# Attention on eight cores: head rows laid out as eight dims by eight rows, filled by transfers on chip

## The edit

The row of head h, dim d, slot n moves from a block of slots (3 + 8n + d) to a grid: partition 8d + 2 + n of its side, so each slot is every eighth partition and holds all heads. Every slot of a half is one transfer from the parts' tile to `qs` or `kb`; the scratch tensors in HBM, `fetch`, `select` and the 0/1 tables are gone. Matmuls of scores contract over 64 partitions. The maxima's rows are partition 0 of every 16: three of a side's four hold the cuts and the fourth is zero. For batches 0 to 7 one transpose of all cuts is copied to `stage` and brought into `qs` by two transfers; the last batch adds its maxima by matmuls with a row of ones. Part of the late normalisation and of the making of `qm` changes engine, input loads change order, the warm-up matmuls are 14, 3 and 10 where they were 22 and 2, five score units are preceded by 2 or 3 of them, and all order strings are new.

```diff
-DIRECT = (0, 1, 2, 3, 4, 5, 6, 7, 8,)
+DIRECT = (NB - 1,)
-SEL_QUADS = 2
-FETCHES = [[range(2, 4)], [range(0, 1), range(1, 4)]]
+STEP = HD
+FIRST_SLOT = STEP - SLOTS
+CUTS = PARTS + 1
-WARM_UPS = (22, 2)
+WARM_UPS = (14, 3, 10)
 PE_TEXT = (
-    "x m0 m1 k0 k1 q0 q1 m2 m3 c0 c1 c2 m4 r0 v0 m5 m6 s0 c3 m7 m8 c4 s1 v1 s2 m9 m10 c5 r1 r2 m11 p0.0 s3 t0 r3 m12 s4 m13 s5 m14 f0 s6 m15 f1 m16 s7 m17 "
+    "m0 x m1 m2 q0 q1 k0 k1 r0 m3 m4 v0 m5 m6 s0.0 m7 v1 r1 m8 m9 m10 r2 s1.0 m11 s2.0 m12 m13 s3.0 p0.0 m14 r3 s4.0 m15 m16 s5.0 s6.3 m17 m18 s7.0 m19 "
...
-        def k_out_rows(half, a):
-            n = len(range(*K_SLOTS[a].indices(SLOTS)))
-            return k_slots[half][:, K_SLOTS[a], :], kparts[:, half, a].rearrange("p (o t) -> p o t", o=1).to_broadcast([P, n, HALF])
...
+        def k_rows(half, n):
+            return kb[FIRST_SLOT + n:P:STEP, half].rearrange("r j t -> r (j t)"), kparts[:, half, K_PART[n]]
+
+        def q_rows(half, n):
+            return qs[FIRST_SLOT + n:P:STEP, half].rearrange("r j t -> r (j t)"), qparts[:, half, Q_PART[n]]
+
+        def stack_wait(engine, half):
+            engine.wait_ge(q_in[half], 16 * SLOTS)
+            for h in range(half + 1):
+                engine.wait_ge(k_in[h], 16 * SLOTS)
+            engine.wait_ge(rows_set, 16)
...
             def load_rows(sp, b):
+                g, half, xs = BATCHES[b]
+                at = queries(b, xs[0]).start
                 sp.wait_ge(staged[b], 1)
-                for c in range(SIDES):
-                    for e in range(2):
-                        sp.dma_start(row_places(b, c)[:, e, :], stage[PARTS * n * c:PARTS * n * (c + 1), b, e * QB:(e + 1) * QB]).then_inc(rows_in[b], 16)
+                for e in range(2):
+                    sp.dma_start(qs[0:P:2 * STEP, half, 2 * g + e, at:at + len(xs) * QB],
+                                 stage[0:SIDES * CUTS * len(xs), b, e * QB:(e + 1) * QB]).then_inc(rows_in[b], 16)
...
+            sp.wait_ge(kb_zeroed, 1)
+            sp.dma_start(kb[0:P:2 * STEP].rearrange("r h j t -> r h (j t)"),
+                         ones_in[0:1].rearrange("r (h t) -> r h t", h=1).to_broadcast([SIDES * CUTS, 2, PAIRS * HALF])).then_inc(rows_set, 16)
+            sp.wait_ge(qs_zeroed, 1)
...
             def send_k(half, a):
                 sp.wait_ge((k_part0, k_part1, k_part2)[a], half + 1)
-                sp.dma_start(*k_out_rows(half, a)).then_inc(k_sent[half], 16)
+                for n in range(SLOTS):
+                    if K_PART[n] == a:
+                        sp.dma_start(*k_rows(half, n)).then_inc(k_in[half], 16)
...
             send_q(0, 0)
             send_q(0, 1)
+            send_q(0, 2)
             send_k(0, 0)
-            send_q(0, 2)
             send_k(0, 1)
             send_k(0, 2)
+            load_rows(sp, 0)
+            send_q(1, 0)
             send_k(1, 0)
...
-            fetch(0, 0)
-            fetch(1, 0)
+            load_rows(sp, 1)
             load_tables()
-            fetch(1, 1)
+            load_rows(sp, 2)
...
+            load_rows(sp, 7)
             store(sp, 0)
...
-                for t in range(HT, TILES):
+                for t in range(HT, HT + HT // 2):
                     ins = pool.tensor_scalar(xn[:, t, :], xk[:, t, :], mv[:, t, 0:1], rstd[:, t:t + 1], ALU.subtract, ALU.mult)
...
+            rest_q(0)
             late_rows()
...
-                    mm = pe.transpose(ps[0:SIDES * PARTS * n, bank, :].bitcast(BF16)[:, 0:P], mcut[:, b, 0:SIDES * PARTS * n], identb[:])
+                    mm = pe.transpose(ps[0:SIDES * CUTS * n, bank, :].bitcast(BF16)[:, 0:P], mcut[:, b, 0:SIDES * CUTS * n], identb[:])
...
-            def turned_scores(n):
+            def turned_scores(n, zeros):
...
-                banks = [s_wait(pe, S_AT["s", n, c]) for c in range(SIDES)]
+                banks = [s_wait(pe, S_AT["s", n, 0])]
+                keep_warm(zeros, banks[0])
+                banks.append(s_wait(pe, S_AT["s", n, 1]))
...
-                            keys = kb[R * c:R * c + ROWS, kt // HT, 2 * g + e, k0:k0 + QB]
+                            keys = kb[R * c:R * (c + 1), kt // HT, 2 * g + e, k0:k0 + QB]
...
+                if b in DIRECT:
+                    for e, kt, x, w, col in pieces:
+                        at = (x - xs[0]) * QB
+                        for c in range(SIDES):
+                            for kh in range(2):
+                                last[c] = pe.matmul(ps[QB * kh:QB * (kh + 1), banks[c], col:col + w], ones[R * c:R * c + PARTS, :],
+                                                    mrow[R * c:R * c + PARTS, e, at:at + w], start=False, stop=True, skip_group_check=True)
...
+            keep_warm(WARM_UPS[2], RING_BANK[0])
...
+            for t in range(HT // 2, HT):
+                ins = act.activation(xn[:, HT + t, :], xk[:, HT + t, :], ACT.Identity, bias=shift[:, t:t + 1], scale=rstd[:, HT + t:HT + t + 1])
...
+                elif what == "h":
+                    dve.wait_ge(q_rotated, 1)
+                    for j in (2 * n[0], 2 * n[0] + 1):
+                        dve.tensor_scalar(qm[:, j, :], qprod[:, 0, 0], jm[:, j:j + 1], None, ALU.mult).then_inc(qm_done[n[0]], 1)
```

More of the change, by code:

```diff
@@ L37 @@
 ROWS = PART0 + SLOTS * HD
[L38 to L41, removed]
 SEL_ROWS = ROWS
-assert ROWS <= R
+STEP = HD
+FIRST_SLOT = STEP - SLOTS
+CUTS = PARTS + 1
+assert FIRST_SLOT > 0 and 2 * CUTS == HD and HD * STEP == R
 VC = HD + 1
@@ L174, in build @@
         jm = sb("jm", [P, JM])
-        sel = sb("sel", [P, 2 * PARTS * SEL_COLS + SEL_PAD], BF16)
-        kones = sb("kones", [P, 1])
+        ones = sb("ones", [P, QB], BF16)
+        mrow = sb("mrow", [P, 2, HQ], BF16)
         rope = sb("rope", [P, 2, T])
@@ L200, in build @@
         rstd = sb("rstd", [P, TILES])
+        shift = sb("shift", [P, HT])
         eps = sb("eps", [P, 1])
@@ L214, in build @@
         mrest = sb("mrest", [P, NB, SIDES, HT])
-        mcut = sb("mcut", [P, NB, SIDES * PARTS * HT], BF16)
-        stage = sb("stage", [SIDES * PARTS * HT, NB, P], BF16)
+        mcut = sb("mcut", [P, NB, SIDES * CUTS * HT], BF16)
+        stage = sb("stage", [SIDES * CUTS * HT, NB, P], BF16)
         pr = sb("pr", [P, PR, SIDES, BANK])
@@ L254, in build @@
         q_rotated, k_rotated = sem("q_rotated"), sem("k_rotated")
-        qm_done = sem("qm_done")
+        qm_done = [sem(f"qm_done{g}") for g in range(F32_BATCHES)]
         q_part0, q_part1, q_part2, q_rested = sem("q_part0"), sem("q_part1"), sem("q_part2"), sem("q_rested")
         k_part0, k_part1, k_part2, k_rested = sem("k_part0"), sem("k_part1"), sem("k_part2"), sem("k_rested")
-        q_sent, k_sent = [sem("q_sent0"), sem("q_sent1")], [sem("k_sent0"), sem("k_sent1")]
-        stack_in = [[sem(f"stack_in{h}_{n}") for n in range(len(FETCHES[h]))] for h in range(2)]
-        selected = [sem(f"selected{g}") for g in range(SEL_QUADS)]
+        q_in, k_in = [sem("q_in0"), sem("q_in1")], [sem("k_in0"), sem("k_in1")]
         bvw_done, pre_read = sem("bvw_done"), sem("pre_read")
@@ L278, in tiles_of @@
             return table.rearrange("p (t c) -> p t c", c=QB)
-        k_slots = k_scr.rearrange("h s r t -> h r s t")
-        q_flat = q_scr.rearrange("s r t -> (s r t)")
-        q_slots = q_flat.rearrange("(h s r t) -> h r s t", h=2, s=SLOTS, r=P)
-        def k_out_rows(half, a):
-            n = len(range(*K_SLOTS[a].indices(SLOTS)))
-            return k_slots[half][:, K_SLOTS[a], :], kparts[:, half, a].rearrange("p (o t) -> p o t", o=1).to_broadcast([P, n, HALF])
[L289 to L309, removed]
+        def k_rows(half, n):
[7 more added lines that the diff above has]
+            engine.wait_ge(rows_set, 16)
         def queries(b, x):
@@ L333, in s_wait @@
             elif at == 0:
-                pe.wait_ge(xnT_act, 3)
+                pe.wait_ge(xnT_done, 3)
             elif at == 1:
@@ L347, in cut_maxima @@
             n = len(BATCHES[b][2])
[L348 to L353, removed]
+            return mcut[:, b, 0:SIDES * CUTS * n].rearrange("p (c a x) -> p c a x", c=SIDES, a=CUTS)
         def copy_rows(copy, b, c):
@@ L358, in copy_rows @@
             if b not in DIRECT:
-                return copy(stage[0:SIDES * PARTS * n, b, :], turned[0:SIDES * PARTS * n, 0:P]).then_inc(staged[b], 1)
-            return copy(row_places(b, c).rearrange("a e (x q) -> a e x q", x=n),
+                return copy(stage[0:SIDES * CUTS * n, b, :], turned[0:SIDES * CUTS * n, 0:P]).then_inc(staged[b], 1)
+            return copy(mrow[R * c:R * c + PARTS, :, 0:n * QB].rearrange("a e (x q) -> a e x q", x=n),
                         turned[R * c:R * c + PARTS, 0:n * P].rearrange("a (x e q) -> a e x q", x=n, e=2)).then_inc(rows_in[b], 1)
[L363 to L371, removed]
         def oraw_columns(b):
@@ L418, in _ @@
             sp.dma_start(xk[:, 2:4, :], x_v[:, 2:4]).then_inc(x_in[1], 16)
+            sp.dma_start(wqk[:, 0:2, :].rearrange("p j d -> p (j d)"), first_in[:, D:3 * D]).then_inc(wq_in, 16)
```

(150 more changed lines are left out.)

42 lines of the change are left out of this document (14 added, 28 removed), and 14 rows, old and new, of tables (ACT_TEXT, PE_TEXT).

## What the kernel has to compute

```python
def attn(x):                                   # x: (4, 1024, 128)
    qkv = (x @ qkv_w + qkv_b).reshape(B, T, 3, H, HD).transpose(2, 0, 3, 1, 4)
    q, k, v = rotary(qkv[0]), rotary(qkv[1]), qkv[2]      # H = 16, HD = 8
    scores = einsum('bhqd,bhkd->bhqk', q, k) * HD ** -0.5
    scores = where(causal_mask, -inf, scores)
    out = einsum('bhqk,bhkd->bhqd', softmax(scores), v)
    return out.transpose(0, 2, 1, 3).reshape(B, T, D) @ out_w + out_b

def ffn(x):
    y = einsum('bnd,do->bno', fft(x, axis=-1), complex(w_freq_real, w_freq_imag))
    return real(ifft(y, axis=-1)) + bias

x = x + attn(layernorm(x))
x = x + ffn(layernorm(x))
```

## The kernel as it stood

| | us |
|---|---|
| time, median of 3 runs (115.37 to 117.0) | 115.42 |
| the profiled execution's own time | 114.6 |
| its span on the slowest core | 112.7 |
| TensorE busy | 94.2 (84%) |
| VectorE busy | 70.3 (62%) |
| ScalarE busy | 62.7 (56%) |
| GpSimd busy | 29.7 (26%) |

### Profiler output for the unedited kernel

The page is one execution under the profiler, slowest core; times in us unless marked ns, Lnnn a source line. Parts: engine busy times, 40 slices in busy tenths (PEclk is TensorE's granted clock), DMA queues, the critical chain, the costliest instruction groups (busy, mean ns, idle before and its releaser), DMA issues.

```text
span 112.7 us, 3982 instructions; the slowest of 8 cores (110.3 to 112.7 us)
## 1 busy us (share of the span) xinstructions
PE 94.2 (84%) x1646; PEld 55.9 (50%) x1646; DVE 70.3 (62%) x148; ACT 62.7 (56%) x132; POOL 29.7 (26%) x70
## 2 busy tenths in 40 slices
PE   5999689999999558998898876677869999999460
PEld 2346255586766336675453444343334474677340
DVE  0584959968639459378899889898792116013431
ACT  4208893375664345556986585977774446364000
POOL 7903964977020200014100200112000007400211
PEclk9999999999999975599999999975555899999985
DMA  2789997084323884300000000000000000100000
GB/s 64 168 179 215 178 253 216 31 196 141 84 100 112 239 195 125 145 28 3 6 0 6 0 6 0 0 6 0 0 0 6 0 9 0 45 7 6 0 23 23
DMA packets 9259, 7.93 MB, mean 70 GB/s; under 512 B 1998, under 2 KB 8110, under 8 KB 9242
## 3 DMA queue, kind: packets, MB, share of 16 engines
q1 hardware_dynamic: 8954, 7.62, 26.4%
q10 hardware_dynamic: 288, 0.07, 0.3%
HBM read 5.06 MB, written 2.62 MB: 68 GB/s over the span
## 4 chain that ended last, share of the span: by engine, by line
PE 56%; ACT 12%; issue 8%; DMA 6%; DVE 5%; POOL 5%; SPq 4%; POOLq 1%; ACTq 0%; DVEq 0%
PE ps L803 15%; PE ps L771 12%; ACT pr L960 9%; PE ps L596 7%; DMA qs<-q_scr 6%; PE ps L704 6%; POOL xn L504 3%; DVE hm L1065 2%; PE ps L784 2%; PE ps L812 2%; PE ps L649 2%; PE ps L818 2%; PE ps L624 2%; SPq L445 1%; SPq L458 1%
## 5 line engine op out<-in xcount | busy, mean ns | idle before, releaser
L960 ACT ACTIVATE pr<-ps 128x512 f32<-128x512 f32 (+3 forms) x80 | 40.1, 552 | 19.5 <-PE ps L784 12.2
L1065 DVE TENSOR_REDUCE hm<-ps 128x2 f32<-128x1024 f32 (+3 forms) x32 | 31.6, 1022 | 6.6 <-PE ps L704 5.0
L771 PE MATMUL ps<-qs,kb 51*64 51x128 bf16 (+3 forms) x432 | 18.6, 268 | 6.6 <-ACT pr L960 6.6
L803 PE MATMUL ps<-pr,v 128*9 128x128 f32 (+3 forms) x432 | 19.3, 318 | 0.3 <-ACT pr L960 0.3
L771 PEld LDWEIGHTS ps<-qs,kb 51*64 51x64 bf16 x432 | 10.2, 115 | 18.0 <-ACT pr L960 9.1
L1065 DVE TENSOR_REDUCE negm<-ps 128x2 f32<-128x1024 f32 (+3 forms) x16 | 12.5, 822 | 5.8 <-PE ps L711 5.7
L704 PE MATMUL ps<-kb,qs 51*64 51x512 bf16 (+3 forms) x128 | 12.9, 407 | 1.8 <-issue 1.1
L803 PEld LDWEIGHTS ps<-pr,v 128*9 128x9 f32 x432 | 10.1, 91 | 6.8 <-issue 1.3
L704 PE MATMUL ps<-kprod,qm 64*64 64x512 f32 (+3 forms) x128 | 11.1, 439 | 0.5 <-issue 0.5
L567 POOL CAST mcut<-negm 128x8 bf16<-128x8 f32 (+1 forms) x8 | 1.5, 188 | 31.3 <-DVE negm L1070 23.5
L596 PE MATMUL ps<-warm 128*128 128x512 bf16 x24 | 8.1, 511 | 1.2 <-DVE warm L1031 1.2
(11 more groups left out here) (123 smaller groups left out, 128.0 us busy)
## 6 DMA issues: line engine op xcount, KB each, us to landing
k_scr<-kparts SPq DMA_DIRECT2D x2, 384.0 KB, 3.8
kb<-k_scr SPq DMA_DIRECT2D x2, 288.0 KB
rope<-in_rope SPq DMA_DIRECT2D x2, 256.0 KB, 6.2
rope<-in_rope SPq DMA_DIRECT2D x1, 512.0 KB, 6.9
q_scr<-qparts SPq DMA_DIRECT2D x4, 128.0 KB, 3.6
k_scr<-kparts SPq DMA_DIRECT2D x2, 256.0 KB, 3.3
kb<-k_scr SPq DMA_DIRECT2D x2, 192.0 KB
late<-in_late SPq DMA_DIRECT2D x1, 320.0 KB, 4.0
```

What stands on the lines that cost most here:

```text
L771: last[c] = pe.matmul(ps[QB * kh:QB * (kh + 1), banks[c], col:col + w], keys, qs[R * c:R * c + ROWS, half, 2 * g + e, at:at + w], start=(c ...
L803: mm = pe.matmul(ps[VQ * i:VQ * i + VC, PV_BANK, at:at + w], v[:, kt, c * PAIRS + 2 * g + e, :], pr[:, n % PR, c, col:col + w], start=(kt ...
L960: act.activation(pr[:, u % PR, c, 0:w], ps[:, S_BANK[S_AT["s", u, c] % S_RING], 0:w], ACT.Exp, scale=SCALE).then_inc(exp_done, 1)
L1065: ins = dve.tensor_reduce(to[:, :, x - xs[0]], ps[:, bank:bank + 2, col:col + n], AX_X, ALU.max, negate=True)
```

## Forecast, written ahead of the run

It took the kernel to be bound by a fill, then three engines taking turns. Gains of 1.5 us at the start and about 5.5 in the middle, less about 0.5, took 6.5 off 115.4: 109.0 us, range 104.5 to 114.0.

## On the chip

Change in run time: -7.3%.

| | before | after |
|---|---|---|
| time, median of 4 runs (us) | 115.86 (115.37 to 117.0) | 107.18 (106.52 to 108.0) |
| the profiled execution's own time | 114.6 | 108.0 |
| its span on the slowest core | 112.7 | 106.2 |

The kernel after takes 0.927 of the time of before, 95% interval 0.915 to 0.939: 8.7 us less. One more run of the kernel before came in with the result, so its median is 115.86 us here. Times are medians of all runs, while ratios leave out runs in a slower state of the chip, which take some per cent longer, so a ratio is not always the quotient of two medians.

The account below looks back on a forecast made before the run.

Parts of the forecast that it names:

- the 1.5 us of the start: Opening: with eight fewer warm-up matmuls, the end of x's first transposes moves up by about 1.5 us.
- The rows of half 1 would land at 33 us for 38.5: Fill: tile-to-tile transfers without the HBM trip land half 1's rows at 33 us rather than 38.5, by bounds.
- Early landing pays only as far as TensorE is relieved: Wait for half 1's rows: TensorE was busy 7.08 of 8 us, so earlier landing needs TensorE relief to pay.
- 5.5 us in the middle: Between start and end: about 5.5 us gained, of the 6.7 us that TensorE is relieved of.
- TensorE is relieved of about 6.7 us: TensorE work removed: selection matmuls about 4.7 us, row transposes 2 us, with shorter copies behind them.
- The selections: Selection matmuls on TensorE go away: (1.48 + 0.86) x 2, about 4.7 us.
- The 2 us of the row transposes: In eight batches eight row transposes become one, about 0.25 us each, 2 us in all.
- 0.5 us for the row transfers: Two small transfers added per batch ahead of its scores, hidden where orders leave room: about 0.5 us lost.
- The danger: TensorE's low clock spreads beyond 75 to 90 us, first scores wait behind SyncE's twelve sends: 116 us; slower, chance 0.12.

## Looking back

### Why the prediction was right, and where its steps were off

The time forecast was 109.0 us (104.5 to 114.0) and the measured one is 107.18: direction and size hold. The main cause of the outcome is the shorter fill, the stretch from the first maximum to the third of batch 4 (the first batch of half 1, the second half of the queries): it took 27.9 us before and 20.0 after. With half 1 sent by way of HBM again the changed kernel took 112.25 us, with about 5 us of TensorE work put back among the early maxima 110.82, and with both 116.91, where the kernel before takes 116.0: these two costs together are enough to undo the whole gain. They are larger than what they stand for. The fill with both was 30.6 us, 2.7 longer than before, so I estimate that about 7 of their 9.8 us are the fill's true share. The rest of the 8.7 us comes behind it, net of what the tail took back.

That the sum came so close is in part luck. Up to the last exponential 12.9 us were won where 5.5 were put; the 1.5 us of the start did not come, and the tail, which had no term, took 3.3 us back.

- **The rows of half 1 would land at 33 us for 38.5.** Right. Before, the fetch ended at 38.45 us and the first maximum of half 1 was being taken at 41.46. After, the last slot landed at 32.6 us in the median of the cores (31.4 to 35.2). On the same core as before that maximum stood at 35.81, although this core had ended its first maximum 2.4 us later than before, and on another core at 32.19.
- **Early landing pays only as far as TensorE is relieved.** This step failed. With the TensorE work put back, the early landing alone still paid: the kernel took 110.82 us with it and 116.91 without. The relief alone paid as well: 112.25 us with it and the late landing, for 116.91. Both parts paid for themselves, and as one sum of 5.5 us in the middle they were too small: 7.9 us were won in the fill and 5.0 behind it.
- **TensorE is relieved of about 6.7 us.** The selections gave what was forecast (4.8 us of busy time for 4.7). The 2 us of the row transposes did not come: they went from 3.3 to 2.1 us of busy time, and the last batch's matmuls with a row of ones added 1.2. That TensorE's busy time fell by 6.9 us (94.2 to 87.3) agrees with 6.7 by chance. It holds 3.5 us of added warm-up matmuls, and against them 4.9 us by which as many score matmuls took less time (18.6 to 16.1 and 12.9 to 10.5). Where the clock was up for most of the time in both kernels (45 to 75.5 us before, 39.6 to 70 after) a single matmul took as long as before: 263 ns for 257 in one group, 359 for 361 in the other. So this is mainly the clock of the stretch from 75 to 90 us, 0.55 before and 1.00 after.
- **1.5 us at the start.** This step failed. The opening warm-up did end 2.9 us earlier (4.64 us of matmuls for 7.55), but the first maximum ended at 17.0 us for 16.8 in the median. On four cores it ended at 16.3 us, on the others at 17.6 to 19.4 (before: 16.1 to 17.7). On the two latest the key projection waited for its weights, which took 8.33 and 7.89 us from issue to landing. The warm-up was the chain's first piece only because data came just then; shortening it showed the next wait.
- **0.5 us for the row transfers.** Too small in size. TensorE stood idle for them for 2.6 us on the slowest core, and on its chain they stand twice, with 3.62 and 3.47 us, each for two transfers of 4 KB. The first pair goes out behind five table loads, whose commands alone keep SyncE from 34.81 to 37.26 us. Of the second all but one part had landed after 1.8 us. The other six pairs on this core landed 1.7 to 2.1 us after their second command. The Trainium skill's page "DMA: Bandwidth & Descriptors", section "Rules for kernel authors", says that below 64 KB a transfer is mostly overhead and that one should be issued early and waited for late. The trace agrees on the overhead, as these 4 KB took 1.7 us or more where 128 KB slots took 2.3. No run here took the row transfers away, so what they cost at the end is argued, not shown.
- **The danger was a clock that falls more, with first scores that wait behind twelve sends: 116 us.** The wait did come: from 23.4 to 37.9 us the chain of the slowest core runs through SyncE's commands, the twelve sends among them, but TensorE stayed busy (7.28 of the 8 us from 31 us on). The late clock went the other way: the low stretch of 13.7 us (75 to 88 us) is gone. The price was off too, as 15 slow microseconds at 0.3 us per step of 1.3 us come to 3.5 us, which gives 112.5 us and not 116. The worth of the late stretch is small: two warm-up matmuls ahead of each of 14 score units of the kernel before cut it to 3.4 us and gave 1.3 us net of the 28 matmuls. Without the warm-up matmuls that the change itself puts ahead of score units the time stayed at 107.86. The Trainium skill's page "TensorE: Matmul & The Clock Gate", section "What's actually happening", says that the gated clock is the default and activity lifts it; the trace agrees: in the kernel before, TensorE was busy for 11.3 of the 15 us ahead of the low stretch, with the warm-up matmuls 14.7 of 15, and the clock of the next 15 us went from 0.56 to 0.89.
- **An early dip of the clock was left, and more time goes with it.** In the changed kernel the four cores without it took 29.0 to 29.7 us from the end of the fill to the 50th of the 80 exponentials, the two with a dip of 3.4 us 30.4 and 30.7, and the two with 6.8 us 32.2 and 32.4. These last two are among the three slowest cores of that execution. With the TensorE work put back no core had the dip, and all eight took 28.3 to 29.5. The dips go with the longer stage; that they cause all of it is not shown.
- **The tail was not foreseen.** The new order puts the low projection behind the last values, and the time from the last exponential to the end grew from 9.6 to 12.9 us. Moved back ahead of the last value units, it made the kernel 104.84 us. By the ratios to before the change gave away 2.8 us there. And of the 3.5 us that the stage from the 60th to the 70th exponential gained (10.2 to 6.7), some 2 were only this work leaving it: its two matmul groups held 1.06 and 0.86 us of the chain of before.

What stays open: how the 5.0 us of the steady stage divide among the new orders, the work that left for the tail, the lighter copies and transposes, and the clock.

### What to carry to other kernels

A transfer on the chain is worth what ends next: ask at once whether the engines that wait for it have room, and test the two together, as two partial causes may each seem small alone (here 4.8 and 2.7 us, 9.8 with both, though that excess is within the noise). Compare busy times by source line: a total that falls as forecast can hide a term that gave nothing. A long stretch at half clock need not cost much where engines wait for one another; test it with filler matmuls before you count on it, and test each stretch by itself. Look at the tail by itself: work that is off the chain among busy batches is on it when it comes last.

### What the runs showed of the hardware

- 24 transfers within SBUF, 128 rows into every eighth partition, took 2.3 us (128 KB) and 2.0 us (64 KB) in the median from issue to landing; SyncE needed some 0.59 us for the command of each. On the slowest core half 1's twelve went out nearly back to back from 24.8 to 33.4 us, and the last landed at 35.2, so the sender, not the data, set the pace.
- All eight cores held the full clock for nearly the whole kernel in one execution: with 24 more warm-up matmuls among the early maxima every core was granted 1.00 for 95.6 us or more in one piece. The changed kernel itself dipped for 3.4 to 6.8 us from about 40 us on, on four of eight cores; on the slowest, TensorE had just waited 1.3 us for rows of maxima. That full clock didn't make up for the work added, 2.7 us by the ratios.
